# Sort passes of the two sides in turns, each counted inside the pass before it, with the side work dealt out anew

**Profiler page.** One profiled execution on the slowest core, in us unless ns is written; L12 is line 12 of the kernel. 1 busy time (PEld: TensorE's weight loads), 2 busy tenths in 40 slices (PEclk: granted clock), 3 DMA queues, 4 the chain that ended last, 5 costly groups with the idle time before them and its releaser, 6 DMA issues. The chain is left out here.

```text
span 6174.1 us, 87417 instructions
## 1 busy us (share of the span) xinstructions
PE 4241.2 (69%) x17850; PEld 2779.3 (45%) x17850; DVE 4751.7 (77%) x16435; ACT 2890.5 (47%) x6695; POOL 4174.2 (68%) x4121
## 2 busy tenths in 40 slices
PE   5569776435988866475454777777487777588885
PEld 3347454223766645364332444444354444244443
DVE  7868786884777767697676988888698888487776
ACT  1246375432433335465444666666344444344443
POOL 3767365664777767575664777777677777577775
PEclk8789998557999988798656877778555555698886
DMA  2542345995444437555886777777544444233332
GB/s 69 151 87 66 56 139 128 317 322 124 146 136 142 140 91 245 166 169 158 258 286 209 265 261 270 260 262 268 212 136 135 139 131 121 80 111 107 110 108 65
DMA packets 791356, 1026.01 MB, mean 166 GB/s; under 512 B 365679, under 2 KB 584347, under 8 KB 778476
## 3 DMA queue, kind: packets, MB, share of 16 engines
q1 hardware_dynamic: 608588, 674.13, 34.5%
q0 software_dynamic: 169856, 348.27, 18.8%
q10 hardware_dynamic: 12576, 0.20, 0.1%
HBM read 622.92 MB, written 480.53 MB: 179 GB/s over the span
## 5 line engine op out<-in xcount | busy, mean ns | idle before, releaser
L1583 PE MATMUL l_acc<-l_x,l_same 128*128 128x256 f32 x1200 | 406.7, 499 | 294.0 <-DMA l_x<-a_rows,l_at 91.2
L2042 PE MATMUL n_prod<-wg,n_xT 128*128 128x264 f32 x1568 | 598.7, 518 | 0.0
L1521 POOL DMA_INDIRECT l_x<-h_rows,l_at x400 | 425.6, 1064 | 198.3 <-issue 110.9
L1921 POOL DMA_INDIRECT n_more<-sum_rows,n_at x392 | 427.5, 1091 | 137.6 <-issue 116.5
L754 PE MATMUL so_rank<-so_hot,ltri 128*128 128x256 bf16 x800 | 267.8, 335 | 341.0 <-DVE so_hot L652 335.6
L1583 PEld LDWEIGHTS l_acc<-l_x,l_same 128*128 128x128 f32 x1200 | 286.9, 251 | 388.7 <-issue 102.1
L1942 POOL TENSOR_SCALAR n_y<-n_x,n_deviation,n_root 128x256 f32<-128x256 f32 x392 | 298.3, 769 | 143.5 <-DVE n_x L1902 129.2
L2042 PEld LDWEIGHTS n_prod<-wg,n_xT 128*128 128x128 f32 x1568 | 342.6, 242 | 111.1 <-issue 32.6
L2008 ACT ACTIVATE n_rec<-n_more,n_off,n_root 128x256 f32<-128x256 f32 x392 | 203.5, 590 | 320.8 <-DVE n_deviation L1826 320.8
L782 POOL DMA_INDIRECT s_sorted<-so_rows,so_at x200 | 204.6, 1023 | 190.1 <-DVE so_at L713 128.5
L612 ACT ACTIVATE n_y<-n_x,n_off,n_rs 128x256 f32<-128x256 f32 x392 | 203.1, 589 | 244.8 <-DVE n_off L604 244.8
(11 more groups left out here) (451 smaller groups left out, 14484.5 us busy)
## 6 DMA issues: line engine op xcount, KB each, us to landing
x_rows<-n_rec SPq DMA_DIRECT2D x98, 1056.0 KB
h_rows<-l_h SPq DMA_DIRECT2D x100, 512.0 KB
l_old<-h_rows SPq DMA_DIRECT2D x100, 512.0 KB
n_x<-x_in SPq DMA_DIRECT2D x98, 512.0 KB
a_rows<-n_y SPq DMA_DIRECT2D x98, 512.0 KB, 4.7
n_x<-a_rows SPq DMA_DIRECT2D x98, 512.0 KB
x_rows<-n_x SPq DMA_DIRECT2D x98, 512.0 KB
out<-n_y SPq DMA_DIRECT2D x98, 512.0 KB, 3.9
```

Source lines behind the costliest of these rows:

```text
L1521: pool.indirect_dma_start(x[:, u, k, :], None, table[:, :], bass.IndirectOffsetOnAxis(ap=at[:, u, k:k + 1], axis=0), bounds_check=rows - 1 ...
L1583: last = pe.matmul(acc[:, t.slot(accs), k, :], same[:, t.slot(4), k, :], x[:, t.slot(4), k, :], start=True, stop=True)
L1921: pool.indirect_dma_start(more[:, v, k, :], None, c.sum_dram[:, :], bass.IndirectOffsetOnAxis(ap=at[:, v, k:k + 1], axis=0), bounds_check= ...
L2042: last = pe.matmul(prod[:, k, 0:HALF], xT[:, t.slot(2), f, k * P:(k + 1) * P], c.wg[:, f, :], start=False, stop=(f == 1))
```

**Starting point.**

| what | value |
|---|---|
| time, median of 3 | 6180.39 us (6171.59 to 6186.08) |
| the profiled execution's own time | 6175.78 us |
| its span in the trace | 6174.1 us |
| busy over the span: TensorE, VectorE, ScalarE, GpSimd | 69%, 77%, 47%, 68% |
| mean granted TensorE clock | 0.769 |

**Computes.**

```python
W = ssp(e_ji_basis @ fw1.T + fb1) @ fw2.T + fb2      # filters, 25,000 edges x 256
...
out = agg @ w2.T + b2
out = ssp(out) @ w3.T + b3                           # nodes without edges get one constant row, c0
...
x = _layernorm(x + _L0_gnn_ref(x, edge_index, ...), axis=-1)
```

**Patch.** The order becomes `s0, d0, s1, d1`, and every pass but the first is counted inside the pass ahead of it: `d0` in `s0`, `s1` in `d0` (from step 8 on, after `s0` has been read back), `d1` in `s1` (from step 8 on). The filter units move from `s0` and `s1` (50 each) to `s1` (60, five in four steps) and `d1` (40, one a step). The node groups move from `d0`, `s1`, `d1` (25, 25, 48) to 36 in `s0`, 36 in `d0` (three in four steps), 12 in `s1` (one in four) and 14 in `d1` (one in two). The loads of `d1` wait for the filter units whose rows they read, two each, where they waited once for all. The loops of the phase are unrolled by 16 steps where they were by 8.

```diff
+    def parts(self, n):
+        return [Step(self.r, self.unroll * n, self.off * n + i) for i in range(n)]
...
     def load_rows(self, sp, t):
         u, rows, side = t.slot(4), self.shared.rows, self.side
+        if self.filters:
+            for unit in t.parts(2):
+                sp.wait_ge(self.filters.stored[unit.slot(4)], 16 * (unit.turn(4) + 1))
+            sp.sem_inc(self.loading, 1)
...
-        order = (d0, s0, s1, d1)
+        order = (s0, d0, s1, d1)
         for before, after in zip(order, order[1:]):
-            after.before = before
-        s0.counted_before, d1.counted_before, s1.counted_before = d0, s0, d1
+            after.before = after.counted_before = before
+        d1.filters = ef
-        nodes = {d0: (25, 2, 0), s1: (25, 2, 25), d1: (NG - 50, 1, 50)}
-        units = {s0: 0, s1: GROUPS}
-        counts = {d0: s0, s0: d1}
+        nodes = {s0: (36, 3, 4, 0), d0: (36, 3, 4, 36), s1: (12, 1, 4, 72), d1: (14, 1, 2, 84)}
+        units = {s1: (60, 5, 4, 0), d1: (40, 1, 1, 60)}
+        counts = dict(zip(order, order[1:]))
...
+        def spread(lag, n, times, every, base, fn):
+            made = []
+            for i in range(times):
+                at = i * every // times
+                def one(t, i=i):
+                    fn(Step(t.r, t.unroll * times, t.off * times + i + base))
+                made.append((lag + at, n // times, every, 0, one))
+            return made
+        LOAD, MEASURE, APPLY, STORE = range(4)
+        def node(p, stage, fn):
+            return spread(((0, 2, 4, 6) if p is d1 else (0, 2, 3, 5))[stage], *nodes[p], fn)
         def unit(p, lag, fn):
-            return [(lag, GROUPS, 1, units[p], fn)] if p in units else []
+            return spread(lag, *units[p], fn) if p in units else []
+        def lead(counter):
+            return 8 if counter in (s1, d1) else 0
...
-                if p is s1:
-                    s0.reload(sp, s1.back)
-                if p is d1:
-                    for u in range(4):
-                        sp.wait_ge(ef.stored[u], len(range(u, 2 * GROUPS, 4)) * 16)
                 for g in range(2):
                     p.load_rows(sp, Step(0, 1, g))
-                if p is s0:
+                if p is d0:
+                    s0.reload(sp, s1.back)
+                if p is s1:
                     d0.reload(sp, d1.back)
...
             for p in order:
-                if p is s0:
-                    s0.first_places(dve)
-                if p is s1:
-                    d1.first_places(dve)
-                    s1.split_digits(dve)
-                    weave(dve, [(0, GROUPS, 1, 0, lambda t: s1.count_hot(dve, t))])
-                    s1.first_places(dve)
+                p.first_places(dve)
                 counter = counts.get(p)
...
-                if p is s1:
-                    pe.wait_ge(d1.heads, 7)
-                    s1.open_counts(pe)
-                    weave(pe, halves(0, lambda t, h: s1.count(pe, t, h)))
-                    place_counts(s1)
                 pe.wait_ge(p.heads, 7)
```

More of the change, by code:

```diff
@@ L632, in __init__ @@
         self.out_dram = (side["rows0"], side["rows"])[number]
-        self.before = self.counted_before = None
+        self.before = self.counted_before = self.filters = None
         sb = lambda m, shape, dt=F32: c.sb(name + m, shape, dt, ctx=ctx)
@@ L944, in sort_and_filter @@
         s1, d1 = SortPass(c, ctx, sh, "s1_", c.s, 1), SortPass(c, ctx, sh, "d1_", c.d, 1)
-        order = (d0, s0, s1, d1)
+        order = (s0, d0, s1, d1)
         for before, after in zip(order, order[1:]):
-            after.before = before
-        s0.counted_before, d1.counted_before, s1.counted_before = d0, s0, d1
+            after.before = after.counted_before = before
         ef, n1 = EdgeFilter(c, ctx), NodeStart(c, a, ctx)
+        d1.filters = ef
         cleared, final = c.sem("so_cleared"), c.sem("so_final")
-        nodes = {d0: (25, 2, 0), s1: (25, 2, 25), d1: (NG - 50, 1, 50)}
-        units = {s0: 0, s1: GROUPS}
-        counts = {d0: s0, s0: d1}
+        nodes = {s0: (36, 3, 4, 0), d0: (36, 3, 4, 36), s1: (12, 1, 4, 72), d1: (14, 1, 2, 84)}
+        units = {s1: (60, 5, 4, 0), d1: (40, 1, 1, 60)}
+        counts = dict(zip(order, order[1:]))
         block = ctx.enter_context(nc.Block())
-        def node(p, lag, fn):
-            return [(lag * nodes[p][1], *nodes[p], fn)] if p in nodes else []
+        def spread(lag, n, times, every, base, fn):
[9 more added lines that the diff above has]
+            return spread(((0, 2, 4, 6) if p is d1 else (0, 2, 3, 5))[stage], *nodes[p], fn)
         def unit(p, lag, fn):
-            return [(lag, GROUPS, 1, units[p], fn)] if p in units else []
+            return spread(lag, *units[p], fn) if p in units else []
         def halves(lag, fn):
             return [(lag + first, n, 1, first, lambda t, h=h: fn(t, h)) for h, (first, n) in enumerate(HALVES)]
+        def lead(counter):
+            return 8 if counter in (s1, d1) else 0
         @block.sync
@@ L981, in _ @@
                     s1.reload(sp, final)
-                weave(sp, unit(p, 0, lambda t: ef.load(sp, t)) + node(p, 0, lambda t: n1.load(sp, t)) +
+                weave(sp, unit(p, 0, lambda t: ef.load(sp, t)) + node(p, LOAD, lambda t: n1.load(sp, t)) +
                       [(0, GROUPS - 2, 1, 2, lambda t: p.load_rows(sp, t))] +
-                      node(p, 2, lambda t: n1.store(sp, t)) + unit(p, 4, lambda t: ef.store(sp, t)))
+                      node(p, STORE, lambda t: n1.store(sp, t)) + unit(p, 4, lambda t: ef.store(sp, t)), 16)
             d1.reload(sp, final)
@@ L987, in _ @@
                 sp.wait_ge(n1.stored[u], 16 * len(range(u, NG, 4)))
+                sp.wait_ge(ef.stored[u], 16 * len(range(u, 2 * GROUPS, 4)))
             sp.wait_ge(final, 32)
@@ L998, in _ @@
             dve.memset(sh.zeros[:, :], 0.0)
-            d0.split_digits(dve)
             s0.split_digits(dve)
-            weave(dve, [(0, GROUPS, 1, 0, lambda t: d0.count_hot(dve, t))])
-            d0.first_places(dve)
+            weave(dve, [(0, GROUPS, 1, 0, lambda t: s0.count_hot(dve, t))])
             for p in order:
-                if p is s0:
-                    s0.first_places(dve)
-                if p is s1:
-                    d1.first_places(dve)
-                    s1.split_digits(dve)
-                    weave(dve, [(0, GROUPS, 1, 0, lambda t: s1.count_hot(dve, t))])
-                    s1.first_places(dve)
+                p.first_places(dve)
                 counter = counts.get(p)
-                lead = 8 if counter is d1 else 0
                 weave(dve, [(0, GROUPS, 1, 0, lambda t: p.mark(dve, t)), (1, GROUPS, 1, 0, lambda t: p.positions(dve, t))] +
-                      ([(lead, 1, 1, 0, lambda t: counter.split_digits(dve))] if counter is d1 else []) +
-                      ([(lead, GROUPS, 1, 0, lambda t: counter.count_hot(dve, t))] if counter else []) +
+                      ([(lead(counter), 1, 1, 0, lambda t: counter.split_digits(dve)),
+                        (lead(counter), GROUPS, 1, 0, lambda t: counter.count_hot(dve, t))] if counter else []) +
                       unit(p, 2, lambda t: ef.softplus_dve(dve, t)) + unit(p, 3, lambda t: ef.add_bias(dve, t)) +
-                      node(p, 2, lambda t: n1.shift_rows(dve, t)) + node(p, 1, lambda t: n1.statistics(dve, t)))
+                      node(p, APPLY, lambda t: n1.shift_rows(dve, t)) + node(p, MEASURE, lambda t: n1.statistics(dve, t)), 16)
         @block.tensor
@@ L1023, in place_counts @@
                 p.sum_counts(pe)
-            d0.open_counts(pe)
-            weave(pe, halves(0, lambda t, h: d0.count(pe, t, h)))
-            place_counts(d0)
+            s0.open_counts(pe)
+            weave(pe, halves(0, lambda t, h: s0.count(pe, t, h)))
+            place_counts(s0)
             for p in order:
-                if p is s1:
-                    pe.wait_ge(d1.heads, 7)
-                    s1.open_counts(pe)
-                    weave(pe, halves(0, lambda t, h: s1.count(pe, t, h)))
-                    place_counts(s1)
                 pe.wait_ge(p.heads, 7)
@@ L1038, in _ @@
                 weave(pe, halves(0, lambda t, h: p.rank_step(pe, t, h)) + unit(p, 0, lambda t: ef.turn(pe, t)) +
-                      (halves(8 if counter is d1 else 0, lambda t, h: counter.count(pe, t, h)) if counter else []) +
-                      unit(p, 1, lambda t: ef.hidden(pe, t)) + unit(p, 2, lambda t: ef.filters(pe, t)))
+                      (halves(lead(counter), lambda t, h: counter.count(pe, t, h)) if counter else []) +
+                      unit(p, 1, lambda t: ef.hidden(pe, t)) + unit(p, 2, lambda t: ef.filters(pe, t)), 16)
                 if counter:
@@ L1047, in _ @@
             for p in order:
-                if p in nodes or p in units:
-                    weave(act, unit(p, 0, lambda t: ef.copy(act, t)) + node(p, 2, lambda t: n1.apply(act, t)) +
```

(3 more changed lines are left out.)

**Predicted.** VectorE at 87% was to bound s0 and d0, GpSimd's pace d1, with TensorE full in s1. Gain 45 us from bare counting, minus 15 for passes, plus 8 for filter waits: 6142 us, 6085 to 6195 in 8 of 10 cases.

**Effect.** Change in run time: +1.1%.

The changed kernel takes 6242.78 us (6241.05 to 6252.35) against 6180.39 before, a ratio of 1.011 (95% interval 1.0093 to 1.0127): slower by 62 us.

The account below looks back on a forecast made before the run.

Parts of the forecast that it names:

- strongest way to the other side: In s1 two units in one step, second product waiting for VectorE's later bias add: 3 us each, 12 places; 6200 us; slower 0.19.
- GpSimd's own pace, 5.3 us a group: In d1, GpSimd's pace sets the pass at 285 us, with DMA load down about a quarter and VectorE at 213 us.
- the 87%: VectorE's share in old d0, applied to 269 us of VectorE work: s0 309 us, d0 with a read-back 320.
- the 75 us of bare counting: Between old s0 and s1 GpSimd stands still; removing it, less 15 and 15 us put back, gains 45 us.
- s1 had been put at 325 us: s1 loses 13 node groups, gains a count and 10 units: about 263 us of VectorE, 300 of TensorE, 325 us.

**Why the prediction was wrong.**

The forecast was 6142 us (6085 to 6195), a gain of 38 us; the kernel takes 6242.78, 62 us more than the 6180.39 before.

**The main cause is how the filter units are dealt out in the third pass, s1: five in four steps, so that in 12 steps two units fall together.** With nothing changed but one unit a step and the last ten behind the pass, the program took 6154.24 us, 0.9972 of the kernel before instead of 1.011, and the time from s1's first scatter to that of d1, the last pass, shrank from 440.3 to 359.7 us. The forecast knew the mechanism and gave it as its strongest way to the other side, but priced it at 12 times 3 us = 36 us and left it out of the sum. That term is the first step that failed: it measured 81 us, 6.7 us for each double step. Three things were missing in the price. The wait is 5.9 us and not 3, since the bias add that takes the first unit's result out of the only PSUM tile (`ef_psf`) stands late in VectorE's next step. It is paid on both sides: VectorE waits 3.9 us for the late product afterwards. And TensorE came back from the wait on its lower clock, so the eight matmuls took 3.75 us instead of 1.99. Nor is it the only wait of a double step: with the bias add moved one step earlier and nothing else changed, s1 gave back only 24 us of the 81. TensorE also waits for ScalarE before the second unit's first product (16.4 us in 12 waits in the changed kernel, 15.0 us in 11 still with the bias add moved). How the other 57 us divide was not separated.

**The last pass, d1, was forecast at 285 us and took 349.2.** The second step that failed is the one that took GpSimd's own pace, 5.3 us a group, as this pass's bound, after DMA load and VectorE work had been found to be less. What was not looked at is when its reads are issued. The reads of edge rows, new in this pass, stand in SyncE's queue behind a load that waits for scattered rows (142.0 us in 28 waits), then take 5.4 us to land, and TensorE needs them in the same step; it waited 49.4 us for them in 260 us. With these reads issued two steps ahead, and nothing else changed, d1 took 294.2 us, close to the forecast, and the program 6180.58 us, a ratio of 1.0017 instead of 1.011. So the reads came too late, by their place in the queue and by their time to land together; the two were not told apart. The DMA engines themselves were not the bound: their share was 0.77 and rose to 0.93 with the edit. The kernel before had shown the pattern in its own s1, with 33.1 us of TensorE's waits for edge rows. The Trainium skill, in "Perfetto Trace Analysis", section "DMA Instruction — HWDGE (DVE, Sync)", says that the sequencer decodes a DMA, waits for its semaphores and is free for the next instruction only once the descriptors are made and its semaphore increments done. The trace agrees: after 7.5 us without an issue the waiting load came out at 1241.65 us, and the edge-row read 2 us behind it.

**The first two passes came out better than forecast.** With 36 node groups and a count each they were put at 309 and 320 us, VectorE at the 87% it had in the old d0. They took 279.5 us and 298.5 us, the latter with the change to s1 included; VectorE was busy for 266.73 of the first 279 us, 96%. So the step that carried the 87% over failed as well, to the good side. In the old d0 (97 to 369 us) VectorE waited 23.7 us for node rows; in the new s0 (97 to 376 us) it never did, and that is the whole difference in its idle time, 36 against 12 us. Why the node rows came in time there was not tested. Against the forecast the first two passes were some 66 us better, and s1 and d1 some 164 us worse, which is nearly all of the 101 us by which the forecast missed.

**The stretch of bare counting came out about as forecast.** The forecast took away the 75 us of bare counting between the old s0 and s1 and put back some 15 us each for the trailing count and for a read-back of sorted keys at the head of a pass. Between d0's last scatter and s1's first there are now 674.3 - 663.0 = 11.3 us, and after the read-backs there are again stretches in which nearly every engine stands:

```profile
380.00:390.00 10.00, 0.00 (x0) 0.00 (x0) 0.00 (x0) 0.00 (x0) 4.39 (x5) 0.63 1.57 51
1110.00:1120.00 10.00, 2.02 (x10) 1.07 (x8) 2.40 (x13) 0.00 (x0) 3.85 (x4) 0.50 1.76 44
```

(Columns: stretch, length, busy time of PE, PEld, DVE, ACT and POOL, clock, DMA share, GB/s.) The second place in the order is 57 us shorter than before. With one unit a step in s1 and the edge rows of d1 read two steps ahead, both at once, the program took 6095.89 us, 0.988 of before: the rest of the change pays, and the loss lies in the two places above. s1 had been put at 325 us, from 300 us of TensorE work and 263 of VectorE, with 15 us for the change of pass behind it. With one unit a step its 50 steps took 304 us and the whole, ten trailing units and the start of d1 included, 359.7; with both edits TensorE was busy for 299 us of it and VectorE for 272. So the load was about as forecast, and load does not explain the 440.3.

**What to carry to other kernels.**

When work is dealt out as n items in m < n steps, follow the single buffers through the step that has two: the second item waits for the step in which the first is taken out, and what stands behind it in the engine's program waits too, as the rank matmuls did here. A sum of busy times per pass does not see this; the 60 units were as much work dealt one way as the other, and 81 us apart. And before a job moves into another pass, look at what will stand ahead of its loads in the issuing queue and how long they take to land there: a read that is needed at once has to be issued some steps ahead, where a load that waits for something slow cannot hold it up.

**What the runs showed of the hardware.**

A wait of TensorE can cost more than its length. In the changed kernel's s1 the same eight matmuls took 3.75 us behind a 5.93 us wait and 1.99 us in the step after, a ratio of 1.9. The granted clock was 1.00 from 796 to 798 us, before the wait, and 0.50 from 804 to 808 us, behind it, that is 2.4 and 1.2 GHz. Not every wait does this: with one unit a step the eight matmuls behind waits of 1.4 us took 1.97 us in most places, and 3.65 us in one (at 918.05 us). In d1 a wait of 2.95 us was followed by four matmuls in 2.07 us that take 1.13 us otherwise:

```profile
1239.72 0.60 PE L828 MATMUL ef_pst<-ident,ef_ea 128*64 128x128 f32 x2 [2.95 <-DMA ef_ea<-d_half_sorted]
1240.26 2.07 PE L836 MATMUL ef_psz<-ef_eaT,fw1T 64*128 64x256 f32 x4
1242.26 3.78 PE L845 MATMUL ef_psf<-fw2T,ef_soft 128*128 128x256 f32 x8
...
1257.77 1.13 PE L836 MATMUL ef_psz<-ef_eaT,fw1T 64*128 64x256 f32 x4
1258.83 1.99 PE L845 MATMUL ef_psf<-fw2T,ef_soft 128*128 128x256 f32 x8
```

With the reads issued two steps ahead, which removed these waits, the granted clock from 1140 to 1360 us rose from 0.84 to 0.95. The Trainium skill, in "TensorE: Matmul & The Clock Gate", section "HAM oscillation — how this bites in real kernels", describes the same pattern: waits for DMA between short bursts throw the engine back to the lower clock each time, so that every burst starts cold. The rows above agree for the wait of 2.95 us for a DMA; those of 5.93 us, in s1, were for VectorE.

A read-back of the sorted keys (`pay_s` or `pay_d`) also holds up the next DMA on SyncE's queue: the issue behind it took 15.50 us, where such an issue takes about half a microsecond. Behind the read-backs at 665.82 and 1106.02 us it was 15.15 us (two issues) and 16.65 us.

```profile
374.70 0.46 SPq L795 DMA_DIRECT2D pay_s<-s_half_sorted  x1
375.20 15.50 SPq L903 DMA_DIRECT2D n_x<-x_in  x1
```
